# Retention, the ternary FFN and the inputs of the second attention in one block, with keys and values interleaved by TensorE

**Trace summary.** One profiled execution on the slowest core, in us unless ns is written; L12 is line 12 of the kernel. 1 busy time (PEld: TensorE's weight loads), 2 busy tenths in 40 slices (PEclk: granted clock), 3 DMA queues, 4 the chain that ended last, 5 costly groups with the idle time before them and its releaser, 6 DMA issues. The chain is left out here.

```text
span 1001.2 us, 21663 instructions
## 1 busy us (share of the span) xinstructions
PE 844.6 (84%) x8068; PEld 669.4 (67%) x8068; DVE 680.0 (68%) x1494; ACT 459.9 (46%) x945; POOL 255.6 (26%) x323
## 2 busy tenths in 40 slices
PE   6999999998599999948989789988788739999940
PEld 5877778776477777724434578876566639999940
DVE  2577778777447777776979526777887875656438
ACT  2543443443477777726945334654533304444410
POOL 1156662212101122220000000022232043565323
PEclk9999999999699999987999899999889659999985
DMA  8400000000000000002467454452122213565437
GB/s 307 154 17 21 16 21 16 21 6 2 1 1 1 2 1 1 2 0 53 116 175 177 107 116 109 116 185 65 62 85 85 85 30 84 148 161 169 109 88 262
DMA packets 73096, 79.48 MB, mean 79 GB/s; under 512 B 22336, under 2 KB 66240, under 8 KB 71616
## 3 DMA queue, kind: packets, MB, share of 16 engines
q1 hardware_dynamic: 68048, 72.36, 24.1%
q0 software_dynamic: 3968, 5.25, 3.3%
q10 hardware_dynamic: 1008, 0.91, 0.3%
HBM read 50.71 MB, written 27.79 MB: 78 GB/s over the span
## 5 line engine op out<-in xcount | busy, mean ns | idle before, releaser
L712 DVE TENSOR_TENSOR r_prob<-r_pS,const 128x512 f32<-128x512 f32 x128 | 79.4, 682 | 32.4 <-PE r_pS L535 32.4
L1052 DVE SCALAR_TENSOR_TENSOR f_gl<-f_g,small_first,f_gh 128x512 fp32r<-128x512 f32 x64 | 47.3, 747 | 41.1 <-ACT f_gh L990 38.8
L1287 PE MATMUL q_pE<-q_xT,att_res 128*128 128x512 f32 x128 | 61.1, 634 | 6.9 <-ACT q_xT L1227 6.9
L931 PE MATMUL f_pY<-wpjT,f_gh 128*128 128x256 f32 x256 | 65.2, 289 | 0.0
L932 PE MATMUL f_pY<-wpjT,f_gl 128*128 128x256 f32 x256 | 62.8, 279 | 0.0
L931 PEld LDWEIGHTS f_pY<-wpjT,f_gh 128*128 128x128 f32 x256 | 48.2, 188 | 15.2 <-issue 13.4
L2213 POOL DMA_INDIRECT sum_dram<-e_yo,y_id x24 | 38.7, 1612 | 70.9 <-ACT e_yo L2302 62.3
L838 POOL TENSOR_SCALAR t_ey<-t_es 128x8 f32<-128x8 f32 x4 | 1.0, 253 | 215.7 <-ACT t_sqrow L1761 215.7
L984 ACT ACTIVATE f_g<-f_pH 128x512 f32<-128x512 f32 x64 | 38.0, 594 | 39.2 <-PE f_pH L920 38.4
L920 PE MATMUL f_pH<-f_xh,wfcT 128*128 128x512 f32 x128 | 53.2, 416 | 1.4 <-DVE f_xl L1046 1.4
L2332 DVE SCALAR_TENSOR_TENSOR e_hl<-e_pH,e_hh 128x320 fp32r<-128x320 f32 x64 | 27.7, 485 | 38.9 <-ACT e_hh L2295 38.9
(11 more groups left out here) (291 smaller groups left out, 2419.9 us busy)
## 6 DMA issues: line engine op xcount, KB each, us to landing
kv_dram<-att_res SPq DMA_DIRECT2D x16, 512.0 KB, 4.4
t_ring<-kv_dram SPq DMA_DIRECT2D x128, 64.0 KB, 2.3
wi<-L_ffn_wi SPq DMA_DIRECT2D x8, 1024.0 KB, 5.5
wo<-L_ffn_wo SPq DMA_DIRECT2D x8, 1024.0 KB, 8.7
x_res<-L_attn_x SPq DMA_DIRECT2D x8, 512.0 KB, 4.9
q_dram<-att_res SPq DMA_DIRECT2D x8, 512.0 KB, 3.2
t_q<-q_dram SPq DMA_DIRECT2D x64, 64.0 KB, 3.0
x_dram<-x_res SPq DMA_DIRECT2D x8, 512.0 KB, 3.0
```

The source lines that it names most:

```text
L712: dve.tensor_tensor(prob[t % 2][:, r, :, :], pS[r][:, :, :], dec[:, r, :, :], ALU.mult)\
L931: pe.matmul(out, gh[c % 4][:, cols], net.wpjT[:, c, :], start=(c == 0 and t % 2 == 0), stop=False, skip_group_check=True)
L1052: dve.scalar_tensor_tensor(out=gl[c % 4][:, :], in0=g[c][:, :], scalar=net.lnw[:, c:c + 1], in1=gh[c % 4][:, :], op0=ALU.mult, op1=ALU.sub ...
L1287: mm = pe.matmul(out[:, :], net.wqkvT[:, k, n * P:(n + 1) * P], xT[p][:, k, :], start=(k == 0), stop=(k == KD - 1))
```

**Old kernel.**

| | before |
|---|---|
| time, median of 3 runs | 1002.65 us (1002.14 to 1003.54) |
| profiled execution, its own time | 1002.86 us |
| its span in the trace | 1001.2 us |
| TensorE busy | 844.6 us (84%) |
| VectorE busy | 680.0 us (68%) |
| ScalarE busy | 459.9 us (46%) |
| GpSimd busy | 255.6 us (26%) |

**Task.**

```python
# layer 0: retention, then a group norm over each batch
qkv = x @ W_qkv                                     # 16 heads of 16
r = (q k^T * decay) v + (q past_kv) * 256
x = ln(x + groupnorm(r))                            # statistics over one batch
# layer 0: ternary feed-forward, hidden size 1024
h = gelu(x @ ternary(W_fc).T)
x = ln(x + ln(h) @ ternary(W_proj).T)
# layer 1: attention over the heads of one token; its inputs
xn = rms(x)
Q, K, V = xn @ Wq.T, xn @ Wk.T, xn @ Wv.T
pQ, pK = elu(Q), elu(K)
...                                                 # attention, MLP, a top-2 expert layer, ln
```

**Modification.** The first three phases become one block: `retention`, `ternary_ffn` and `attention_inputs` now return functions for each engine, and `first_layer_and_inputs` calls them one after the other on each engine. The tail of retention (group norm, turn back, row norms of its last batch) is issued between the first chunks of the FFN; the tail of the FFN stands beside the first items of the inputs. Buffers and PSUM banks are laid out again so that the stages can overlap. In the inputs stage TensorE makes keys and values as 16 matmuls of 64 weight columns by 128 tokens per item, in place of 2 of 128 by 512. They are written with a stride of four into PSUM, on both halves of the partitions, so that VectorE finishes an item in one operation of 128 partitions. Result buffers are doubled, and a key or value store is split into two.

```diff
-PHASES = [retention, ternary_ffn, attention_inputs, attention_mlp_and_route, experts_and_sum]
+PHASES = [first_layer_and_inputs, attention_mlp_and_route, experts_and_sum]
...
+def first_layer_and_inputs(net, ctx):
...
+    nc.all_engine_barrier()
+    block = ctx.enter_context(nc.Block())
+    @block.sync
+    def _(sp):
+        r_sync(sp)
+        q_sync(sp)
...
+    @block.scalar
+    def _(act):
+        take_inputs, rest_of_inputs = q_scalar(act)
+        f_scalar(act, r_scalar(act), take_inputs)
+        rest_of_inputs()
+    @block.tensor
+    def _(pe):
+        f_tensor(pe, r_tensor(pe), q_tensor(pe))
+    @block.vector
+    def _(dve):
+        f_vector(dve, r_vector(dve), q_vector(dve))
```

```diff
 # ternary_ffn, TensorE
         for k in range(KD):
             turn(0, k)
+        norm_sums()
+        totals()
         for b in range(BATCH + 1):
             for c in range(NH):
                 if b < BATCH:
                     up(b, c)
+                if b == 0 and c == 0:
+                    spread_sums()
+                if b == 0 and c in (3, 4):
+                    for t in (2 * c - 6, 2 * c - 5):
+                        turn_back(t)
...
+                if b == BATCH and c == 1:
+                    turn_inputs()
...
+        project_inputs()
 # ternary_ffn, VectorE
+        def rows_of_retention(c):
+            if c == 0:
+                group_affine()
+            if c in (1, 2):
+                for j in (2 * c - 2, 2 * c - 1):
+                    norm_rows(BATCH - 2, j)
+            if c in (3, 4):
+                pair = (2 * c - 6, 2 * c - 5)
+                for j in pair:
+                    add_rows(BATCH - 1, j)
+                for j in pair:
+                    measure_rows(BATCH - 1, j)
+            if c in (5, 6):
+                for j in (2 * c - 10, 2 * c - 9):
+                    norm_rows(BATCH - 1, j)
...
         for b in range(BATCH):
             for c in range(NH):
                 low_part(b, c)
+                if b == 0:
+                    rows_of_retention(c)
+                if b == BATCH - 1 and c == 3:
+                    set_up()
+                    norm_inputs(0, 0)
...
         last_rows(BATCH - 1)
-        norm(BATCH - 1)
+        first_inputs(lambda: norm(BATCH - 1))
```

```diff
 # attention_inputs
-    res = [part(n) for n in range(3)]
+    res = [[spare[:, (3 * p + n) * KD * SEQ:(3 * p + n + 1) * KD * SEQ].rearrange("p (k t) -> p k t", k=KD) for n in range(3)] for p in two]
 # ScalarE
+        def rest():
...
+            body(0, 0, False, True)
+            act.wait_ge(net.x_ready.sem, net.x_ready.after(BATCH))
+            act.wait_ge(net.q_rs_ready.sem, net.q_rs_ready.after(BATCH))
+            for r in range(RING):
+                for quarter in range(4):
+                    clear(r, quarter)
+                body(r + 1, 1 - r % 2, True, True)
 # TensorE
+        def interleaved(out, part, j, p):
+            for i in range(RUN):
+                cols = slice(part * DIM + i * ROWS4, part * DIM + (i + 1) * ROWS4)
+                for k in range(KD):
+                    for h in two:
+                        tile = slice((2 * j + h) * P, (2 * j + h + 1) * P)
+                        to = out[h * ROWS4:(h + 1) * ROWS4, :].rearrange("r (t i) -> r t i", i=RUN)[:, :, i]
+                        mm = pe.matmul(to, net.wqkvT[:, k, cols], xT[p][:, k, tile], start=(k == 0), stop=(k == KD - 1))
+            return mm
...
-                for k in range(KD):
-                    mm = pe.matmul(out[:, :], net.wqkvT[:, k, n * P:(n + 1) * P], xT[p][:, k, :], start=(k == 0), stop=(k == KD - 1))
+                if n < 2:
+                    for k in range(KD):
+                        mm = pe.matmul(out[:, :], net.wqkvT[:, k, n * P:(n + 1) * P], xT[p][:, k, :], start=(k == 0), stop=(k == KD - 1))
+                else:
+                    mm = interleaved(out, n // KD, n % KD, p)
 # VectorE
-                for half in two if n >= 2 else ():
-                    dst = res[n // KD][0:ROWS4, :, n % KD * 2 + half]
-                    rows = slice(half * ROWS4, (half + 1) * ROWS4)
-                    if n < 4:
-                        ins = dve.tensor_scalar(dst, rl[n % 2][rows, :], 1.0, None, ALU.subtract)
-                    else:
-                        ins = dve.tensor_copy(dst, pV[n - 4][rows, :])
+                elif part == 1:
+                    ins = dve.tensor_scalar(to, rl[n % 2][:, :], 1.0, None, ALU.subtract)
+                else:
+                    ins = dve.tensor_copy(to, pV[n - 4][:, :])
```

More of the change, by code:

```diff
@@ L213, with retention @@
 PIECE = KD * HID // (2 * TPB)
-def retention(net, ctx):
+def retention(net, lasting, ctx):
     nc, a = net.nc, net.args
@@ L221, in sb, with last @@
         return ctx.enter_context(nc.sbuf_tensor("r_" + name, shape, dt))
+    def last(name, shape):
+        return lasting.enter_context(nc.sbuf_tensor("r_" + name, shape, F32))
     def ps(name, shape):
@@ L227, in sig @@
         return Signal(net, net.short, "r_" + name, head)
+    gst = last("gst", [P, 2, TPB])
+    gsum = last("gsum", [P, 4])
+    gaff = last("gaff", [P, 3, KD])
+    bst = last("bst", [P, TPB, 6])
+    mv = last("mv", [P, TPB, 2])
+    rstd = last("rstd", [P, TPB])
+    y1 = [last(f"y1{i}", [P, DIM]) for i in range(TPB)]
     w, pkv_raw, gnw, gnb = net.w, net.pkv_raw, net.gnw, net.gnb
     pkv = sb("pkv", [P, KD, P])
-    rT, yT, square = sb("rT", [P, KD, SEQ]), sb("yT", [P, KD, SEQ]), sb("square", [P, TPB, KD, P])
+    behind = KD * 3 * DIM + 2 * KD * HID
+    rT, yT = (net.room[:, behind + i * KD * SEQ:behind + (i + 1) * KD * SEQ].rearrange("p (k n) -> p k n", k=KD) for i in range(2))
+    u_sums = net.room[0:3, behind + 2 * KD * SEQ:behind + 2 * KD * SEQ + 2 * DIM].rearrange("p (s d) -> p s d", s=2)
+    square = sb("square", [P, TPB, KD, P])
     two = range(2)
@@ L277, in retention @@
     zeroed = sig("zeroed")
+    net.normalized, net.u_kept = sig("normalized", TPB), sig("u_kept")
     kT_made = sig("kT_made")
@@ L336, in _, with gpsimd @@
                 next_turned(b, t)
[L337 to L341, removed]
+    def gpsimd(pool):
         def group_pow(b):
@@ L406, in _, with scalar @@
             row_pow(BATCH - 1, t)
[L408 to L409 removed]
+    def scalar(act):
         def take(b, t):
@@ L488, in _, with keep_norm_sums, keep_spread_sums, tensor @@
         result(BATCH - 1, TPB - 1)
[L489 to L496, removed]
+        def keep_norm_sums():
+            act.wait_ge(u_made.sem, u_made.after(1))
+            nc.scalar.activation(u_sums, pL[0:3, :, :], ACT.Copy).then_inc(u_taken.sem, 1)
+        def keep_spread_sums():
+            act.wait_ge(u_made.sem, u_made.after(2))
+            nc.scalar.activation(net.u_both[:, :, :], pO, ACT.Copy).then_inc(net.u_kept.sem, 1)
+        return keep_norm_sums, lambda: normed(BATCH - 1), keep_spread_sums
+    def tensor(pe):
         pe.wait_ge(w_in.sem, w_in.after(16))
@@ L623, in spread_sums @@
             pe.wait_ge(u_taken.sem, u_taken.after(1))
-            pe.matmul(pO, net.table["ones"][0:3, :], u_sums[:, :, :], start=True, stop=True).then_inc(u_made.sem, 1)
+            pe.matmul(pO, net.table["ones"][0:3, :], u_sums, start=True, stop=True).then_inc(u_made.sem, 1)
         def batch(b, before, behind):
@@ L656, in _, with vector @@
         mix(BATCH - 1, TPB - 1)
[L657 to L664, removed]
+        return norm_sums, lambda: totals(BATCH - 1), spread_sums, lambda t: turn_back(BATCH - 1, t, 4 * TILES)
+    def vector(dve):
         steps = Steps(dve_step.sem)
@@ L775, in add_rows @@
             dve.wait_ge(x_full.sem, x_full.after(16 * BATCH))
+            if not isinstance(b, int) or b:
+                dve.wait_ge(net.normalized.sem, net.normalized.after(i + 1 - TPB))
             dve.tensor_tensor(y1[t][:, :], pB[t % 2], flat(i), ALU.add).then_inc(back_taken.sem, 1)
@@ L788, in norm_rows @@
             dve.wait_ge(rstd_ready.sem, rstd_ready.after(i + 1))
-            dve.tensor_scalar(flat(i), y1[t][:, :], mv[:, t, 0:1], rstd[:, t:t + 1], ALU.subtract, ALU.mult)
+            dve.tensor_scalar(flat(i), y1[t][:, :], mv[:, t, 0:1], rstd[:, t:t + 1], ALU.subtract, ALU.mult)\
+                .then_inc(net.normalized.sem, 1)
         def batch(b, before, behind):
@@ L811, in batch @@
                         measure_rows(b - 1, j)
-            if before:
+            if before and behind:
                 for j in range(TPB):
@@ L824, in _ @@
         batch(BATCH - 1, True, False)
[L825 to L832, removed]
+        return norm_rows, lambda: group_var(BATCH - 1), lambda: group_affine(BATCH - 1), add_rows, measure_rows
+    return sync, gpsimd, scalar, tensor, vector
 def rstd_of(pool, steps, out, var, eps, net, scale=1.0):
@@ L840, in rstd_of, with batches @@
     return pool.tensor_tensor(out, out, net.table["minushalf"][:, 0:out.shape[1]], ALU.pow)
-def batches(eng, body, steps=None, per=0):
-    body(0, 0, False, True)
+def batches(eng, body, steps=None, per=0, first=None):
```

(170 more changed lines are left out.)

59 lines of the change are left out of this document (24 added, 35 removed).

**Estimate beforehand.** The prediction saw time lost at two seams where every engine drains, and in the inputs stage, paced by ScalarE or VectorE, then TensorE. Savings of 13 + 12 + 5 = 30 us gave 973 us, range 962 to 988.

**Effect.** Run time went down by 3.0%.

| | before | after |
|---|---|---|
| time, median | 1003.1 us (4 runs, 1002.14 to 1011.44) | 974.13 us (4 runs, 973.39 to 979.12) |
| ratio | | 0.9696 (95% interval 0.9667 to 0.9725) |
| profiled execution, its own time | 1002.86 us | 973.39 us |
| its span | 1001.2 us | 971.7 us |
| TensorE / VectorE / ScalarE busy | 844.6 / 680.0 / 459.9 us | 841.2 / 642.7 / 457.7 us |

The account below looks back on a forecast made before the run.

Parts of the forecast that it names:

- the inputs stage: Stage after the FFN: three batches stay at 13 us, four gain about 1 us each, some store waits go; net 5 us.
- the first seam: From retention's last matmuls to the FFN's first up-projection: some 14 us saved, 1 to 2 given back, net 13 us.
- what comes back in the first FFN batch: Retention's tail, moved inside the first FFN batch, was to give back perhaps 1 to 2 us.
- the second seam: From the FFN's last down-projection into the inputs: second batch begins near 455 us, before near 468; net 12 us.
- Three batches with ring clears: In the inputs: ScalarE is busy 12.6 of 13 us and nothing there gets shorter, so they stay at 13 us.
- the other batches: Inputs batches without ring clears: VectorE, 12 of 13 us busy, gets shorter; TensorE then paces at 11.5; four gain about 1 each.
- the waits on stores: In the inputs: doubled buffers remove some of them; no size of its own, counted within the net 5 us.
- the way to slower: In the inputs: 64-column halves run one after the other, adding some 43 us, ending near 1016 us; chance of slower 0.10.

**Why the prediction was right, and where it was off.**

The kernel went from 1003.1 to 974.1 us, a ratio of 0.9696 (0.9667 to 0.9725). The main cause is that the stages no longer drain between blocks: from retention's last matmuls to the FFN's first up-projection TensorE takes 5.3 us in place of 19.5, and at the FFN's end it waits 2.7 us for VectorE in place of 15.2. The granted clock, about 0.5 behind both holes before, stays at 1.00 there. With the blocks merged and keys and values left as they were, the kernel already took 0.9757 (0.9725 to 0.9789) of the time before, 24.4 of the 30.5 us. With the inputs stage changed (interleaving and doubled buffers together) and the blocks left apart it took 0.9916 (0.9888 to 0.9944), 8.4 us.

**Right: the size of the hole at the first seam.** The prediction took 14 us off the time from retention's last matmuls to the FFN's first up-projection, on the ground that the first FFN batch needs only rows normalized long before. The gap went from 19.5 to 5.3 us, 14.3 less.

**Off: what comes back in the first FFN batch.** It allowed 1 to 2 us for retention's tail inside that batch, and netted the seam at 13. The stretch from the first up-projection to the first column sums grew from 13.6 to 18.2 us, so the seam's net was 9.6. Three things were in it. TensorE stood 2.2 us for VectorE's first adds of retention's rows, because it issues the turn of the second pair of tiles one chunk after the first; with that turn one chunk later the wait was gone and the stretch took 15.5 us. Behind the wait the granted clock was 0.57 over 4 us; with the blocks merged alone, the same wait and the clock at 1.00, the stretch took 16.7 us. So the wait cost 1.1 us and the half clock 1.5. And the tail is work: a spread of sums, 8 transposes, and the copies and adds of ScalarE and VectorE between their chunks. The prediction counted the tail by its matmuls and not by the order in which two engines take turns in it. The old stretch also had the half clock behind the long drain in it (12 up-projection passes of 0.43 us that go at 0.23 in the new one, some 2.3 us), so against full clock the added cost is nearer 7 us than 4.7.

**Off the other way: the second seam.** It was put at 12 us net: the second batch starting near 455 us where it had started near 468, one more rounded off. Measured from the FFN's last down-projection, the second batch's queries start 17.3 us later where they had started 33.6 us later, 16.3 us less. On the old time axis that is 453.3 in place of 469.6. The mechanism was the forecast one: VectorE has the FFN's last rows until then, TensorE waits 2.7 us for it where it had waited 15.2, and the second batch waits for the copy behind it. The shorter wait is 12.5 of the 16.3 us. Most of the rest is the clock, which the prediction left out: behind the long wait it was 0.50 over 8 us, and the first batch's 16 query and key passes took 9.6 us where full clock takes 6.9, its transposes 2.0 in place of 1.0. Each end was read some 1.6 us off. The errors of the two seams, 3.4 and 4.3 us, nearly cancel, so that the total of 973 us came out so close is in part luck.

**Right in its total, by luck: the inputs stage.** The forecast was 5 us, and the stretch from the second batch's queries to the attention stage gave 4.4. Three batches with ring clears were to stay at 13 us because ScalarE fills them. They take 12.9 now (ScalarE 12.6 of 13 us busy), but one of them had taken 11.2 before, and the three together are 1.7 us slower. In the other batches VectorE was said to set the pace, so that its shorter writes would gain about 1 us in each of four. That step failed. The 12 of 13 us on which it rested are of a batch with clears. The last full batch before took 11.18 us with TensorE busy for all of it and VectorE for 10.8; now it takes 11.94 us, again with TensorE busy throughout (the forecast was 11.5). TensorE set the pace on both sides, and the interleaved passes cost it 0.8 us a batch.

What made three later batches 3.8 us faster is what the prediction named in passing, the waits on stores. Before, VectorE waited 3.5 us until the single query buffer was stored, TensorE stood 3.7 us behind it, and the granted clock then fell to 0.57 over 4 us, which made the next 16 passes 1.8 us longer. With two result buffers VectorE waits for no store. With the blocks merged and single buffers for keys and values, VectorE waited 3.9 us for the key store instead. The end of the stage is 2.3 us shorter. The changed inputs stage as a whole brought some 6 to 8 us of time (30.5 less 24.4, and 8.4 alone), though it took 37 us of busy time off VectorE (680.0 to 642.7). How much of it is the interleaving and how much the doubled buffers no run shows; the store wait and the clock behind it, 3.7 and 1.8 us, would make up most of it by an estimate from the trace of the kernel before.

**Right in kind, wrong in size: the way to slower.** It said that 64-column halves that run one after the other would cost 43 us and end near 1016 us. With each item's matmuls ordered so that neighbours share a half, the kernel took 1.0015 (0.9993 to 1.0038) of the time before: 32 us over the changed kernel, all of the gain. So the pairing does carry the change. The size was off because such a pass was costed at 110 ns, a quarter of the 0.44 us of a full-width 512-column pass. It took 94 ns, and paired ones 57, so a batch took 16.6 us and not 18. The Trainium skill, TensorEngine Tiling (Array Packing), section When to Use Tiling, gives two-fold column tiling for 64 weight columns; the runs show the overlap, at 94 / 57 = 1.65-fold and not two-fold.

Not settled: with retention's second pair of turned tiles one chunk later, the way from retention's last matmuls to the first column sums was 1.1 us shorter, but at 0.9669 (0.9615 to 0.9723) the time does not show it beyond its spread. The other 1.5 us that its first FFN batch was shorter came from half clock that in that run stood ahead of the batch.

**What to carry to other kernels.**

Where stages are blocks of their own, measure from the last full-rate matmul of one to the first of the next, and take in what runs at a lower granted clock behind the hole. If the next stage's first inputs are ready early, most of it can go: here 14.3 of 19.5 us at one seam, of which 4.7 came back, and 16.3 us at the other. Part of what comes back is two engines taking turns in the tail, so leave a chunk between a handover and its answer (1.1 us here). Taking work off an engine is worth only the distance to the next one that fills the batch, and which one that is has to be read batch by batch: a window of one kind of batch says nothing of the others, and the waits on stores belong in the reading too: one cost TensorE 3.7 us here, and the clock behind it 1.8. Here keys and values as matmuls of 64 weight columns cost nearly the same as full ones (3.65 us for two items in place of 3.44) while neighbours in the program lay in different halves of the columns, and 5.99 us when they did not; the loop order is part of the layout.

**What the hardware showed that was not expected.**

- Passes of 64 weight columns by 128 tokens, all in one half of the array's columns, took 94 ns, less than the 107 ns that 128 columns of tokens take in a 512-column full-width pass (0.43 us for the whole pass). No run here tells why.
- The same wait of 2.20 us of TensorE was followed by a granted clock of 0.57 over 4 us in two kernels (the changed one and the one with the halves in turn), near the lower of the two levels, 1.2 of 2.4 GHz, and by 1.00 in the one with the blocks merged alone. TensorE was 1.80 us busy of the 4 us ahead in all three. With the second pair of tiles issued later the 0.57 stood behind an earlier wait of 1.85 us. Each is one profiled execution, and no run here tells what decides it.
- The later stages, the same in every kernel here, took 436.6 to 440.7 us in the six traces, so single times carry some us that are not the change's.
